# Expert MLPs of a vision tower: the first layer's 192 channels stacked as 128 plus 64, and TensorE's order of the two layers turned

## The edit

The first layer's input is laid out as 128 channels and, below each other on 128 partitions, the remaining 64 twice. The second copy holds their low parts, so that one product covers high and low; five products in place of six for each 128 hidden units. The stored rows get 64 more columns, and the first layer's weights are stored with their last 64 channels twice. On TensorE `layer1` of the next tile goes ahead of `layer2`; on VectorE `parts` goes ahead of `result` and `keep`. ScalarE's and GpSimd's order is as it was.

```diff
+COLS = 256
+SROW = COLS + SETS
...
                     sp.dma_start(rows[bass.ds(at.n, 1), :, :, 0:C].rearrange("b p t c -> (b p) t c"), n2[at.u % 2][:])\
                         .then_inc(rows_stored[at.u % 2], 16)
+                    sp.dma_start(rows[bass.ds(at.n, 1), :, :, C:COLS].rearrange("b p t c -> (b p) t c"),
+                                 n2[at.u % 2][:, :, 128:C]).then_inc(rows_stored[at.u % 2], 16)
...
-        w1b, w2b = two("w1", [CH, Q1, 2, WC], F32R), two("w2", [128, Q2, 2, WC], F32R)
+        w1b, w2b = two("w1", [128, Q1, 2, WC], F32R), two("w2", [128, Q2, 2, WC], F32R)
...
-                            for c in range(2):
-                                q, at = divmod((c * FT + 2 * k + i) * 128, WC)
-                                f = slice(at, at + 128)
-                                mm = split3(pe, l1_bank[k][:, i, :], w[:, q, 0, f], w[:, q, 1, f], x_[0][:, c, :],
-                                            x_[1][:, c, :], c == 0, c == 1)
+                            out_, (q, at) = l1_bank[k][:, i, :], divmod((2 * k + i) * 128, WC)
+                            f = slice(at, at + 128)
+                            pe.matmul(out_, w[:, q, 0, f], x_[:, 0, :], start=True, stop=False)
+                            pe.matmul(out_, w[:, q, 0, f], low[:], start=False, stop=False)
+                            pe.matmul(out_, w[:, q, 1, f], x_[:, 0, :], start=False, stop=False)
+                            q += Q1 // 2
+                            pe.matmul(out_, w[:, q, 0, f], x_[:, 1, :], start=False, stop=False)
+                            mm = pe.matmul(out_, w[:, q, 1, f], x_[:, 1, :], start=False, stop=True)
...
                     turn(tile(1))
+                    layer1(tile(2))
                     layer2(tile(3))
-                    layer1(tile(2))
...
-                    act.copy(xt[0][tile.p][:].rearrange("p c t -> p (c t)"), turn_bank[0:CH, :]).then_inc(xhi, 1)
+                    act.copy(xt[tile.p][:].rearrange("p c t -> p (c t)"), turn_bank).then_inc(xhi, 1)
...
-                    dve.tensor_tensor(xt[1][tile.p][:].rearrange("p c t -> p (c t)"), turn_bank[0:CH, :],
-                                      xt[0][tile.p][:].bitcast(F32).rearrange("p c t -> p (c t)"), ALU.subtract)\
-                        .then_inc(xlo, 1)
+                    hi, half = xt[tile.p], slice(C - 128, 128)
+                    dve.tensor_tensor(xt_lo[tile.p][:], turn_bank[:, 0:TS], hi[:, 0, :].bitcast(F32), ALU.subtract)
+                    dve.tensor_tensor(hi[half, 1, :], turn_bank[half, TS:2 * TS], hi[half, 1, :].bitcast(F32),
+                                      ALU.subtract).then_inc(xlo, 1)
...
                     x_lo(tile(1))
+                    parts(tile(2))
                     result(tile(3))
                     keep(tile(1))
-                    parts(tile(2))
...
+    w1 = np.stack([w1[:, 0:128], np.concatenate([w1[:, 128:]] * 2, axis=1)], axis=1)
```

More of the change, by code:

```diff
@@ L73 @@
 QE = Q1 + Q2
-SROW = C + SETS
+COLS = 256
+SROW = COLS + SETS
 SLOTS = 10
@@ L469, in _ @@
                 for i in range(2):
-                    sp.wait_ge(rows_stored[i], 32 * IMAGES // 2)
+                    sp.wait_ge(rows_stored[i], 48 * IMAGES // 2)
                     sp.wait_ge(chunk_out[i], 16 + 16 * (ALL_E * QE // 2))
@@ L985, in residual @@
                     wait(dve, proj_done, at, 1, 1)
-                    wait_dma(dve, rows_stored, at, 32, back=2)
+                    wait_dma(dve, rows_stored, at, 48, back=2)
                     dve.tensor_tensor(h1[at.u % 2][:], m_rows, h_new[at.u][:], ALU.add).then_inc(m_read, 1)
@@ L1188, in _ @@
                 sp.wait_ge(scales_out, 1)
-                sp.dma_start(expert_in.rearrange("(t p) c -> p t c", p=T)[:, :, C:SROW], scale_tiles[:])\
+                sp.dma_start(expert_in.rearrange("(t p) c -> p t c", p=T)[:, :, COLS:SROW], scale_tiles[:])\
                     .then_inc(const_in, 16)
@@ L1430, in experts @@
         scale = two("scale", [128, 2])
-        xt = [two("xt_hi", [CH, 2, TS], F32R), two("xt_lo", [CH, 2, TS], F32R)]
+        xt = two("xt", [128, 2, TS], F32R)
+        xt_lo = two("xt_lo", [128, TS], F32R)
         act_f = two("act", [128, FT, TS])
@@ L1583, in turn @@
                         for c in range(2):
-                            mm = pe.transpose(turn_bank[0:CH, c * TS + n * 128:c * TS + (n + 1) * 128],
-                                              rows[tile.p][:, n, c * CH:(c + 1) * CH], identity[:])
+                            mm = pe.transpose(turn_bank[:, c * TS + n * 128:c * TS + (n + 1) * 128],
+                                              rows[tile.p][:, n, c * 128:(c + 1) * 128], identity[:])
                     mm.then_inc(turned, 1)
@@ L1592, in layer1 @@
                     landed(pe, w1_loaded, tile, 16)
-                    w, x_ = w1b[tile.p], [xt[a][tile.p] for a in range(2)]
+                    w, x_, low = w1b[tile.p], xt[tile.p], xt_lo[tile.p]
                     for k in range(3):
@@ L1637, in weights1 @@
                     act.dma_start(w1b[p][:].bitcast(F32).rearrange("p q a n -> p q (a n)"),
-                                 w_parts[bass.ds(e * QE, Q1), 0:CH].rearrange("q p n -> p q n"), cond=new)\
+                                 w_parts[bass.ds(e * QE, Q1)].rearrange("q p n -> p q n"), cond=new)\
                         .then_inc(w1_loaded[p], 16)
@@ L1696, in keep @@
                     since(dve, ydone, tile, 1, -1)
-                    dve.tensor_copy(scale[tile.p][:], rows[tile.p][:, :, C + which]).then_inc(kept, 1)
+                    dve.tensor_copy(scale[tile.p][:], rows[tile.p][:, :, COLS + which]).then_inc(kept, 1)
                 def x_lo(tile):
@@ L1804, in _layout @@
     w_experts = np.zeros((ALL_E, QE, 128, WC), np.float32)
-    w1 = w1.reshape(ALL_E, 2, CH, HID).transpose(0, 2, 1, 3).reshape(ALL_E, CH, Q1, WC)
+    w1 = np.stack([w1[:, 0:128], np.concatenate([w1[:, 128:]] * 2, axis=1)], axis=1)
+    w1 = w1.transpose(0, 2, 1, 3).reshape(ALL_E, 128, Q1, WC)
     w2 = w2.reshape(ALL_E, FT, 128, C).transpose(0, 2, 1, 3).reshape(ALL_E, 128, Q2, WC)
-    w_experts[:, :Q1, :CH] = w1.transpose(0, 2, 1, 3)
+    w_experts[:, :Q1] = w1.transpose(0, 2, 1, 3)
     w_experts[:, Q1:] = w2.transpose(0, 2, 1, 3)
```

## What the kernel has to compute

```python
h = tok(x)                      # 64 images, 14x14 patches of 16x16x3 -> 192 channels, class token, layer norm
h = h + attn(layernorm(h))      # 12 heads, causal, rotary
n = layernorm(h)                # 64 * 197 = 12608 tokens
def expert_mix(n, route, W1, b1, W2, b2):
    for e in range(4):          # 192 -> 768 -> 192
        out += (route == e) * (gelu(n @ W1[e] + b1[e]) @ W2[e] + b2[e])
common = expert_mix(n, argmax(softmax(n @ Wsc + bsc)), W1c, b1c, W2c, b2c) * scale_c
unique = expert_mix(n, argmax(softmax(n @ Wsu + bsu)), W1u, b1u, W2u, b2u) * scale_u
dropped = rank of the token in its common expert >= 12608 / 4
out = h + common + dropped * unique
```

## Baseline

| | before |
|---|---|
| time, median of 3 runs | 2272.37 us (2271.86 to 2276.11) |
| the profiled execution, its own time | 2282.77 us |
| its span | 2281.0 us |
| mean granted clock of TensorE | 0.901 |
| busy: PE, DVE, ACT, POOL | 1827.6, 1549.4, 982.3, 1416.5 us |

### One profiled run, no edit

One profiled execution on the slowest core, in us unless ns is written; L12 is line 12 of the kernel. 1 busy time (PEld: TensorE's weight loads), 2 busy tenths in 40 slices (PEclk: granted clock), 3 DMA queues, 4 the chain that ended last, 5 costly groups with the idle time before them and its releaser, 6 DMA issues. The chain is left out here.

```text
span 2281.0 us, 61177 instructions
## 1 busy us (share of the span) xinstructions
PE 1827.6 (80%) x18297; PEld 1634.3 (72%) x18297; DVE 1549.4 (68%) x3641; ACT 982.3 (43%) x1927; POOL 1416.5 (62%) x1727
## 2 busy tenths in 40 slices
PE   2799999899899898998999810019988889897996
PEld 2688878788788787887887610019877888896996
DVE  3578878788788787887887368706555555564665
ACT  2356656566566565665665400003323232232332
POOL 3456666666666666666665217756777777674564
PEclk9799999999999999999999555559999999898998
DMA  2445556556555565565564112032222552522642
GB/s 80 122 133 173 165 156 171 154 166 170 149 169 166 150 176 152 163 175 149 169 175 114 44 18 2 2 85 49 40 38 39 122 124 36 122 33 54 165 67 65
DMA packets 192583, 256.90 MB, mean 113 GB/s; under 512 B 72179, under 2 KB 151674, under 8 KB 192328
## 3 DMA queue, kind: packets, MB, share of 16 engines
q1 hardware_dynamic: 143048, 194.76, 31.5%
q0 software_dynamic: 34048, 24.54, 7.4%
q10 hardware_dynamic: 15232, 34.45, 5.4%
HBM read 314.85 MB, written 96.15 MB: 180 GB/s over the span
## 5 line engine op out<-in xcount | busy, mean ns | idle before, releaser
L958 DVE TENSOR_REDUCE s_row_max<-psum 100x4 f32<-100x800 f32 (+2 forms) x320 | 283.3, 901 | 60.3 <-PE psum L567 55.3
L794 ACT ACTIVATE s_p_k<-psum 100x800 f32<-100x800 f32 (+2 forms) x320 | 240.4, 775 | 136.8 <-PE psum L595 136.7
L1617 PE MATMUL psum<-s_e_w,s_e_act_hi 128*128 128x384 f32 x864 | 280.3, 389 | 22.0 <-DVE s_e_act_lo L1717 20.9
L1074 POOL TENSOR_SCALAR_AFFINE_SELECT s_p_k<-s_p_k 100x400 f32<-100x400 f32 (+2 forms) x320 | 193.1, 613 | 165.8 <-ACT s_p_k L794 165.5
L1677 ACT ACTIVATE s_e_act<-psum,s_e_b 128x256 f32<-128x256 f32 x444 | 182.8, 472 | 238.5 <-PE psum L176 215.7
L1039 POOL TENSOR_TENSOR s_rstd<-s_var_eps,s_minus_half 100x2 f32<-100x2 f32 x192 | 133.0, 693 | 209.1 <-DVE s_var_eps L903 209.1
L1538 POOL DMA_INDIRECT out_rows<-s_e_y,s_e_idx_out x140 | 226.0, 1614 | 52.6 <-issue 41.4
L174 PE MATMUL psum<-s_e_xt_hi,s_e_w 96*128 96x256 f32 x888 | 252.6, 284 | 0.0
L176 PE MATMUL psum<-s_e_xt_hi,s_e_w 96*128 96x256 f32 x888 | 249.6, 281 | 0.0
L175 PE MATMUL psum<-s_e_xt_lo,s_e_w 96*128 96x256 f32 x888 | 249.6, 281 | 0.0
L1666 ACT CAST s_e_xt_hi<-psum 96x512 fp32r<-96x512 f32 x76 | 44.2, 582 | 461.9 <-issue 255.4
(11 more groups left out here) (202 smaller groups left out, 5511.3 us busy)
## 6 DMA issues: line engine op xcount, KB each, us to landing
s_e_w<-w_parts ACTq DMA_DIRECT2D x152, 1152.0 KB
s_x_in<-in_x SPq DMA_DIRECT2D x64, 600.0 KB, 5.3
s_q_stack<-qk_dram SPq DMA_DIRECT2D x384, 75.0 KB, 2.6
s_k_stack<-qk_dram SPq DMA_DIRECT2D x384, 75.0 KB, 2.7
w_parts<-s_w_part SPq DMA_DIRECT2D x56, 384.0 KB
qk_dram<-s_qkt_hi SPq DMA_DIRECT2D x64, 300.0 KB, 2.7
qk_dram<-s_qkt_lo SPq DMA_DIRECT2D x64, 300.0 KB, 3.2
s_w_raw<-in_w_experts SPq DMA_DIRECT2D x56, 192.0 KB, 5.2
```

The costliest lines, as they stand in the source:

```text
L794: ins = act.activation(dst.rearrange("p (s a) q -> p a s q", a=2), t_banks[:, :, at0:at0 + (b - a) * n].rearrange("p a (s q) -> p a s q", ...
L958: ins = dve.tensor_reduce(rmax[at.u % 2][:, t, 0:HEADS].rearrange("p (a s) -> p a s", a=2)[:, :, a:b], s_banks[:, :, at0:at0 + (b - a) * n ...
L1074: ins = pool.affine_select(out=d, in_=d, compare_op=ALU.is_ge, fill=0.0, base=0, pattern=[[0, 2 * (b - a)], [1, T]], channel_multiplier=-1)
L1617: pe.matmul(l2_bank[p][n], act_p[0][p][:, f, s], w2b[p][:, q, :, at:at + C], start=(f == 0), stop=False, skip_group_check=True)
```

## Expected

GpSimd's transfers at 10.1 us a tile were to bound the first pass, a chain of waits through the second layer at 9.35 the second. 2272 + 17 (second pass) + 8 (new experts) = 2297; predicted 2296 us, range 2262 to 2325.

## On the chip

The edit cost 5.9% of the run time.

| | before | after |
|---|---|---|
| time, median | 2274.24 us (2271.86 to 2278.86, 4 runs) | 2411.91 us (2405.24 to 2418.25, 4 runs) |
| ratio | | 1.0591, 95% interval 1.0574 to 1.0608 |
| profiled execution: its time, its span | 2282.77, 2281.0 us | 2405.24, 2403.5 us |
| busy PE, DVE, ACT, POOL | 1827.6, 1549.4, 982.3, 1416.5 us | 1814.9, 1575.6, 970.8, 1412.0 us |
| first expert pass begins (GpSimd clears its row buffers) | 1514.2 us | 1500.9 us |

The last two rows are read from one profiled execution of each kernel. The stages ahead of the experts did not get longer: the passes begin 13 us earlier after, within what all eight profiled executions of this document show (1501 to 1515 us). The loss is in the two passes: 86 us in the first, 50 in the second. No engine has much more to do, so this is waiting.

The account below looks back on a forecast made before the run.

Parts of the forecast that it names:

- The ring that the forecast counted: Expert passes: waits from second layer through GELUs, parts, result, keep, gather and transposes; 18.7 us per two tiles, 9.35 a tile.
- That layer now ends TensorE's iteration, so the GELUs start late: Expert passes: ScalarE waits for tile i-3's second layer to reload weights, so tile i-2's GELUs start an iteration's end late.
- 9.35 us a tile, under GpSimd's 10.1, so the first pass stays: First pass keeps GpSimd's 10.1 us a tile; in the second, 9.35 is 0.8 us over before, plus 17 us.
- The prediction's own terms 1.1, 5.4 and 4.2: Us to the first GELU pair, for VectorE's parts, result and keep, and from gather to transposes; summed there as 10.8.
- TensorE's iteration, put at 7.9 us: TensorE's time per tile in the expert passes: 8.6 - 0.7 = 7.9 us, added to 10.8 to give 18.7.
- At each new expert ... allow 8 us in all: Expert changes: first-layer weights, a third more bytes, asked for later and needed sooner, 8 us instead of 14 between; costs 8.
- Six products fewer save 0.7 us a tile, only in the second pass: Second pass, TensorE: six products of 256 columns at an estimated 0.11 us each; 15 us saved over 22 tiles.
- the extra row store hides behind the attention stage: Ahead of the experts: storing the additional row data adds no time, being covered by the attention stage.
- The way to the other side, 2257 us: Second pass: keep and gather come early enough, TensorE's saving stays, 2272 - 15 = 2257 us; faster by over 0.2% given 0.16.

## Afterwards

### Why the prediction was wrong

The forecast was 2296 us, slower by 24; measured was 2412, slower by 138. The direction was right and the size was not. The ring that the forecast counted exists, but it was neither the longest one nor of the length given: where it led, the kernel took 2376 us.

**The main cause.** In the changed kernel ScalarE and VectorE wait for each other once per tile, 11.4 us a tile in the first pass and about 11.1 in the second. ScalarE's loop ends with the load of both biases, which waits until VectorE has made the result of tile i-3. VectorE used to make it ahead of `parts`; now `parts` of tile i-2 comes first, and that waits for GELUs that ScalarE issues behind its previous bias load. So the chain closes into a ring: result 2.2 us, bookkeeping of loads and the high copy 4.7, first GELU pair 0.9, `parts` 3.6: 11.4 us. With VectorE's order put back alone the kernel took 2290 us, 122 less; with TensorE's order put back alone it still took 2390. With both new orders kept and only two waits of ScalarE moved behind its GELUs (the second layer's bias load with its wait for the result, and the second layer's weight load with its wait for that layer) it took 2283.

**"That layer now ends TensorE's iteration, so the GELUs start late": right, but it was the second ring, not the first.** The prediction followed one ring: second layer, GELUs, `parts`, result, `keep`, gather, transposes, second layer two tiles on. I looked for waits of ScalarE that the new order of TensorE makes later, and found the reload of the second layer's weights. I did not go through ScalarE's loop for waits that the new order of VectorE makes later. There stood the one on `ydone` in `biases`: the bias load waits for the result. This is the step that failed: a ring of 11.4 us was missing, where the one of 9.35 was held against GpSimd's 10.1 and nothing longer was looked for. The wait is passed in every iteration, though the load behind it is needed only when the expert changes. With only the bias wait moved the kernel took 2376 us, with only the weights' wait moved 2417, with both 2283. Either alone leaves the other ring.

GELUs whose inputs are ready still stand behind the load that waits: in the changed kernel the last product that they need was issued at 1743.18, the bias load at 1745.34, and the GELUs began at 1750.09. The Trainium skill, Perfetto Trace Analysis, section "Tensor Engine Instruction (MATMUL, LD_WEIGHTS)", says of the engines' execution queues that "ACT/DVE/GPSIMD are strict FIFO"; the order of these rows agrees.

**"9.35 us a tile, under GpSimd's 10.1, so the first pass stays": wrong twice.** The ring that led had 11.4 us, so the first pass grew by 86 us. And the second ring too was sized too low: where it led, with only the bias load split so that its wait left the ring, two tiles took 21.4 us in the first pass (10.0 and 11.4) and about 21 in the second, not 18.7. (The prediction's own terms 1.1, 5.4 and 4.2 make 10.7, not 10.8; that changes nothing.) One term was TensorE's iteration, put at 7.9 us. The timeline of PE in that run, transposes only:

```profile
1751.52 1.12 PE L1589 MATMUL psum<-s_identity,s_e_rows 128*128 128x128 f32 x4 [3.77 <-DMA s_e_rows<-expert_in,s_e_idx_in]
...
1761.66 0.66 PE L1589 MATMUL psum<-s_identity,s_e_rows 128*128 128x128 f32 x4 [0.18 <-DMA s_e_rows<-expert_in,s_e_idx_in]
...
1773.61 0.96 PE L1589 MATMUL psum<-s_identity,s_e_rows 128*128 128x128 f32 x4 [3.35 <-DMA s_e_rows<-expert_in,s_e_idx_in]
```

From the first row to the end of work before the second are 10.0 us, and 8.6 us to the idle time before the third. The iteration that follows the long idle time is the slow one, by the clock: both hold 58 matmuls, at a mean granted clock of 0.73 of full speed in the first and 1.00 in the second. From that run's windows (length; PE, PEld, DVE, ACT, POOL busy; PEclk; DMA share; GB/s):

```profile
1751.50:1761.40 9.90, 9.88 (x58) 9.72 (x58) 4.12 (x12) 0.59 (x1) 7.47 (x8) 0.73 0.32 47
1761.66:1770.20 8.54, 7.80 (x58) 7.39 (x58) 6.11 (x15) 2.89 (x7) 4.98 (x5) 1.00 0.23 23
```

At the upper clock TensorE was busy 7.8 us, so the 7.9 were right for an iteration without idle time ahead of it. Another term was left out: from the start of `keep` to the start of the gather it releases 1.1 us go by. The way of that ring up to the transposes at 1751.52, from the timelines of that run:

```profile
1740.28 0.52 DVE L1731 CAST s_e_act_hi<-s_e_act 128x512 fp32r<-128x512 f32 x1 [6.59 <-ACT s_e_act L1691]
...
1746.12 0.17 DVE L1712 COPY s_e_scale<-s_e_rows 128x2 f32<-128x2 f32 x1
...
1747.24 1.07 POOL L1530 DMA_INDIRECT s_e_rows<-expert_in,s_e_idx_in  x1 [1.60 <-DVE s_e_scale L1712]
```

From the end of the second layer (its last product was issued at 1738.49 and took 0.25 us) to `parts` 1.5 us (put at 1.1), to the start of `keep` 5.8 (5.4 with `keep`), to the gather 1.1 (nothing), to the transposes 4.3 (4.2), then the iteration of 10.0 (7.9): 22.7 us for this pair of tiles.

**"At each new expert ... allow 8 us in all": the right place, a third of the size.** TensorE's new order made its difference there and almost nowhere else. Between the changed kernel and the one with TensorE's order alone put back (2412 and 2390 us), seven of the 77 gather intervals are 2.4 to 6.1 us longer, 24.5 us together, and the other 70 differ by less than half a microsecond in sum. Near five of these seven TensorE waited for the first layer's weights, in six waits of 11.8 us together, the longest of which is this (timeline of PE after), and with its order put back this wait does not occur:

```profile
2188.04 0.36 PE L1603 MATMUL psum<-s_e_xt,s_e_w 128*128 128x256 f32 x1 [4.02 <-DMA s_e_w<-w_parts]
```

What the rest of these intervals is was not tried.

**"Six products fewer save 0.7 us a tile, only in the second pass": near in the sum, partly by luck.** With both orders as before and only the products changed, the kernel took 2262 us, 12 less, where this term alone was put at 15. But the steady pace of its second pass went from 8.6 to 8.3 us a tile, not to 7.9: TensorE was busy 53.3 of 59 us there, no longer 95%, so it no longer led all the time. Only with both new orders and ScalarE's two waits moved was the pace 7.8 to 8.0. In the profiles the second pass was 8 us shorter (180 for 188) and the first 10 (568 for 578), though its steady pace was 10.0 to 10.2 as before; the profiled execution of the kernel before was itself 8 us above the median, and what shortened the passes at their ends and expert changes was not isolated. That the extra row store hides behind the attention stage was right as far as the time shows.

**The way to the other side, 2257 us, with keep and gather early enough,** was not what this change does, but what the products do when the orders stay: 2262.

| VectorE's order | TensorE's order | time |
|---|---|---|
| before | before | 2262.20 us |
| before | new | 2290.12 us |
| new | before | 2389.91 us |
| new | new | 2411.91 us |

All four have the five products. VectorE's new order costs 128 or 122 us, TensorE's 28 or 22, depending on the other.

### What to carry to other kernels

When a change moves work on one engine, list every wait on what that work signals, on all engines and also those in front of loads that seldom run, and follow each round until it comes back: a ring's length per tile is what counts, even where every engine is idle a quarter of the time or more (TensorE was busy 299 of 400 us in the first pass of the changed kernel, VectorE 220). Put a wait that an in-order engine passes in every iteration behind its urgent work; here two such moves were worth 129 us together, and one of them alone 36 and the other nothing. Look at a large "issue" idle time for a wait that the view does not name. Slack under the leading engine is no reason to stop looking for a longer ring.

### What the runs showed of the hardware

TensorE's granted clock fell while TensorE was working, after an idle time and not in it. In the changed kernel it read 1.00 of full speed in every half microsecond from 1740 to 1751.5 us, through an idle time of 3.62 us that ended at 1750.50; 0.50 from 1752.0 to 1755.0, with TensorE busy throughout; 1.00 again from 1755.5. In the next iteration it read 0.50 from 1762.5 to 1765.5. The timeline of PE after, products of 256 columns, a pair ahead of the fall and a pair 2.4 us later:

```profile
1751.44 0.28 PE L1607 MATMUL psum<-s_e_xt,s_e_w 128*128 128x256 f32 x1
1751.55 0.28 PE L1608 MATMUL psum<-s_e_xt,s_e_w 128*128 128x256 f32 x1
...
1753.80 0.41 PE L1604 MATMUL psum<-s_e_xt_lo,s_e_w 128*128 128x256 f32 x1
1754.01 0.41 PE L1605 MATMUL psum<-s_e_xt,s_e_w 128*128 128x256 f32 x1
```

Start to start is 0.11 us in the first pair and 0.117 on average over the eleven products up to 1743.18, at the upper level (2.4 GHz), and 0.21 at the lower (1.2 GHz). From 1600 to 2000 us the mean granted clock was 0.88 of full speed after and 0.94 before. The Trainium skill, TensorE: Matmul & The Clock Gate, section "Wait — 56ns, not 53.3ns?", gives the time from start to start as the columns divided by 1.2 GHz at the lower level and by 2.4 GHz with about 2.5 ns more at the upper: for 256 columns an estimated 213 and 109 ns. The trace agrees at the lower and shows slightly more at the upper.

In the changed kernel the slow products lay off the ring of ScalarE and VectorE, which holds no matmul. With only the bias load split they lay in the leading ring: its TensorE iteration of 10.0 us came behind an idle time of 3.77 us and had a mean granted clock of 0.73.
